# Holding back all but the first loads of an attention and expert layer until x has landed

### What does this kernel compute?

```python
xn = layernorm(x)                        # x: (8, 512, 128), one of the 8 per core
x = x + attn(xn, ...) + ffn(xn, ...)

def attn(x, ...):
    xn = layernorm(x) * gamma + beta     # a second layernorm, of the first one's output
    q, k, val = xn @ Wq + bq, xn @ Wk + bk, xn @ Wv + bv      # 16 heads of 8
    p = pe @ Wpos                        # pe: table of sines and cosines
    AC = einsum(q + u, k)
    BD = relative_shift(einsum(q + v, p))
    return softmax((AC + BD) / sqrt(d)) @ val @ Wf + bf

def ffn(x, ...):                         # router x @ Wr, the best 2 of 8 experts
    for e in range(8):
        x1, x3 = split(x @ W13[e])
        out += cw[:, e] * ((silu(x1) * x3) @ W2[e])
```

### Which lines change?

The table is split into identity and pe, and the projection weights into q (64 KB), k, v and router (132 KB), and p (64 KB). Only x, the identity, the q weights, the masks and the small columns are issued at once. SyncE then waits for x and issues all other loads in the order k/v/router weights, wpt, p weights, pe, trig, enc, experts. ScalarE copies the q weights behind the square roots, as before, and the p weights later, behind the first split of q. TensorE waits for the identity, no longer for the table and the copy of the p weights, ahead of the first turn.

```diff
-            sp.dma_start(tab[:, :], table).then_inc(s["tab_in"], 16)
+            sp.dma_start(idf, table[:, S:S + P]).then_inc(s["idf_in"], 16)
             sp.dma_start(msk[:, :], masks).then_inc(s["cols_in"], 16)
+            sp.wait_ge(s["x_in"], 16)
+            sp.dma_start(wpj[:, 2 * D:], wproj[:, 2 * D:]).then_inc(s["wkv_in"], 16)
             sp.dma_start(wpt[:, :], wpos_t).then_inc(s["wpt_in"], 16)
+            sp.dma_start(wp_sb, wproj[:, 0:D]).then_inc(s["wp_in"], 16)
+            sp.dma_start(pe_sb, table[:, 0:S]).then_inc(s["pe_in"], 16)
             sp.dma_start(trig_sb[:, :], trig).then_inc(s["trig_in"], 16)
             sp.dma_start(enc[:, :, :], encoded).then_inc(s["enc_in"], 16)
             load_expert(0)
...
-            act.dma_start(wpj[:, :], wproj).then_inc(s["wpj_in"], 16)
+            act.dma_start(wq_sb, wproj[:, D:2 * D]).then_inc(s["wq_in"], 16)
             act.dma_start(cols[:, :], colsd).then_inc(s["cols_in"], 16)
...
             act.activation(warm[:, 0:1], eps_c[:, 0:1], ACT.Sqrt)
-            act.wait_ge(s["wpj_in"], 16)
-            four_copies(wp4, wp_sb[:, NT * HD:D], "wp4_made")
             act.wait_ge(s["aggr"], T)
...
+            act.wait_ge(s["wq_in"], 16)
             four_copies(wq4, wq_sb, "wq4_made")
...
+            act.wait_ge(s["wkv_in"], 16)
             four_copies(wk4, wk_sb, "wk4_made")
...
             hold_high(0, "qv")
+            act.wait_ge(s["wp_in"], 16)
+            four_copies(wp4, wp_sb[:, NT * HD:D], "wp4_made")
             hold_high(0, "k")
...
             keep_busy(ac_ps, 14)
-            pe.wait_ge(s["tab_in"], 16)
-            pe.wait_ge(s["wp4_made"], 1)
+            pe.wait_ge(s["idf_in"], 16)
             pe.wait_ge(s["norm2"], 1)
...
             pe.wait_ge(s["wp4_made"], 1)
+            pe.wait_ge(s["pe_in"], 16)
             project_p(2)
```

More of the change, by code:

```diff
@@ L182, in build @@
         k_ps = (pv_ps, y_ps, y_ps, y_ps)
-        names = """x_in wpj_in tab_in cols_in rows_in order_in wf_in wpt_in trig_in enc_in consts_set pad_set ones_set
+        names = """x_in wq_in wkv_in wp_in idf_in pe_in cols_in rows_in order_in wf_in wpt_in trig_in enc_in consts_set pad_set ones_set
             placed_set edge_set zeros_set
```

### What does the profiler show before the change?

One profiled execution on the slowest core, in us unless ns is written; L12 is line 12 of the kernel. 1 busy time (PEld: TensorE's weight loads), 2 busy tenths in 40 slices (PEclk: granted clock), 3 DMA queues, 4 the chain that ended last, 5 costly groups with the idle time before them and its releaser, 6 DMA issues.

```text
span 207.0 us, 4998 instructions; the slowest of 8 cores (202.1 to 207.0 us)
## 1 busy us (share of the span) xinstructions
PE 181.7 (88%) x1741; PEld 121.6 (59%) x1741; DVE 152.9 (74%) x332; ACT 139.8 (68%) x264; POOL 127.5 (62%) x173
## 2 busy tenths in 40 slices
PE   7697989996399999998889899989989999989864
PEld 2243446653276676674477486665667677756653
DVE  0648977878858859867976977777868978779752
ACT  2665464896527966787568776857678956588841
POOL 8555057485633790979893985979895946354300
PEclk9969999999759999999699999999999999999995
DMA  5992032765976464107253617065003250000001
GB/s 124 276 289 89 0 147 60 277 133 161 200 148 206 112 196 136 71 1 253 54 204 105 203 35 263 14 203 185 22 2 127 81 206 0 3 2 0 3 0 51
DMA packets 8175, 24.03 MB, mean 116 GB/s; under 512 B 1176, under 2 KB 4184, under 8 KB 6104
## 3 DMA queue, kind: packets, MB, share of 16 engines
q1 hardware_dynamic: 7864, 23.45, 37.2%
q10 hardware_dynamic: 288, 0.28, 0.6%
HBM read 15.06 MB, written 8.67 MB: 115 GB/s over the span
## 4 chain that ended last, share of the span: by engine, by line
PE 57%; DVE 19%; issue 8%; ACT 7%; POOL 5%; DMA 2%; DVEq 0%; ACTq 0%; POOLq 0%
PE bank L735 11%; PE bank L703 9%; PE bank L688 7%; PE bank L674 6%; PE bank L747 6%; PE bank L716 4%; DVE PTl L966 3%; DVE hb L997 3%; PE bank L659 3%; PE bank L662 3%; DMA acc<-x 2%; ACT hb L532 2%; PE bank L615 2%; PE bank L619 2%; DVE hb L1005 1%
## 5 line engine op out<-in xcount | busy, mean ns | idle before, releaser
L521 ACT ACTIVATE bdr<-bdr,nmax 128x512 f32<-128x512 f32 x64 | 46.2, 722 | 20.7 <-DVE nmax L959 20.4
L966 DVE TENSOR_TENSOR PTl<-bank,PTh 128x512 f16<-128x512 f32 x64 | 43.6, 683 | 2.9 <-ACT PTh L526 2.8
L703 PE MATMUL bank<-tab,bdr 128*128 128x128 f32 x256 | 39.7, 279 | 5.7 <-DVE PTl L966 5.2
L526 ACT ACTIVATE PTh<-bank 128x512 f16<-128x512 f32 x64 | 37.5, 588 | 4.2 <-PE bank L703 4.0
L703 PEld LDWEIGHTS bank<-tab,bdr 128*128 128x128 f32 x256 | 29.5, 143 | 17.7 <-issue 12.8
L735 PE MATMUL bank<-xnT,w 128*128 128x512 f16 (+1 forms) x144 | 36.3, 390 | 2.2 <-DVE placed L921 1.2
L389 POOL TENSOR_SCALAR hh<-hb 128x512 f16<-128x512 f32 (+1 forms) x24 | 14.8, 615 | 27.2 <-DVE hb L1005 26.3
L392 POOL TENSOR_TENSOR hl<-hb,hh 128x512 f16<-128x512 f32 (+1 forms) x24 | 27.8, 1158 | 2.0
L674 PE MATMUL bank<-slot_k,slot_qu 32*128 32x512 f16 x64 | 24.8, 387 | 4.4 <-DVE nmax L959 3.5
L959 DVE CUSTOM_DVE_ANT_0 bdr<-bank,placed 128x512 f32<-128x512 f32 x32 | 22.0, 689 | 8.5 <-PE bank L688 8.0
L959 DVE CUSTOM_DVE_ANT_0 bdr<-bank,bdr 128x512 f32<-128x512 f32 x32 | 21.9, 684 | 4.2 <-PE bank L674 3.9
(11 more groups left out here) (135 smaller groups left out, 332.4 us busy)
## 6 DMA issues: line engine op xcount, KB each, us to landing
scratch<-bdw SPq DMA_DIRECT2D x8, 1026.0 KB, 8.0
bdr<-scratch SPq DMA_DIRECT2D x8, 1024.0 KB, 5.0
wstage<-W SPq DMA_DIRECT2D x8, 344.0 KB
w2stage<-W SPq DMA_DIRECT2D x8, 128.0 KB
trig_sb<-trig SPq DMA_DIRECT2D x1, 640.0 KB, 8.0
enc<-encoded SPq DMA_DIRECT2D x1, 513.0 KB, 10.2
w2stage<-W SPq DMA_DIRECT2D x8, 44.0 KB
tab<-table SPq DMA_DIRECT2D x1, 320.0 KB, 6.6
```

The costliest lines, as they stand in the source:

```text
L521: act.activation(e, e, ACT.Exp, bias=nmax[:, k % GU:k % GU + 1], scale=-1.0).then_inc(s["exp_done"], 1)
L526: act.activation(PTh[:, k % PTR, :], turned_bank(k)[:, :], ACT.Copy).then_inc(s["hi_made"], 1)
L703: mm = pe.transpose(turned_bank(k)[:, c * P:(c + 1) * P], scores_of(k)[:, c * P:(c + 1) * P], idf)
L966: V.tensor_tensor(PTl[:, k % PTR, :], turned_bank(k)[:, :], PTh[:, k % PTR, :], ALU.subtract).then_inc(s["lo_made"], 1)
```

### What were the times without the change?

| | |
|---|---|
| time, median of 3 runs | 211.66 us (209.34 to 218.14) |
| span of the profiled execution | 207.0 us (slowest of 8 cores; the others 202.1 to 206.6) |
| busy, share of the span | PE 88%, DVE 74%, ACT 68%, POOL 62% |
| core 0, 7.3 to 9.0 us | TensorE busy 0.00 us, granted clock 1.00, DMA share 1.07, 348 GB/s |
| core 1, 7.3 to 9.0 us | TensorE busy 0.82 us, granted clock 1.00, DMA share 0.98, 283 GB/s |
| core 0, copy of the k weights (L477) | starts at 10.34 us |
| core 0, first work on wpt (L330) | starts at 10.04 us |
| core 0, projection of p (L612) | starts at 14.78 us |
| core 0, first work on trig (L909) | starts at 16.37 us; the load is issued at 2.57 us and lands 8.0 us later |
| core 0, first work on enc (L688) | starts at 20.56 us; the load is issued at 3.04 us and lands 10.2 us later |

### What was expected?

The prediction took the start to be bound by the landing of x; 1.4 us from x and 1.6 us from projections made 3.0 us, and core spans raised the counted gain to 3.5 to 4, giving 207.7 us (range 205.3 to 210.8).

### Faster or slower?

New time over old: 1.056, so slower.

The changed kernel takes 221.49 us (median of 6 runs, 220.79 to 224.0) against 210.94 us before (6 runs, 209.23 to 218.14). The ratio is 1.056 with a 95% interval of 1.051 to 1.061: it is 5.6% slower.

What follows compares the result with a forecast made beforehand.

Steps and rivals of the forecast that it cites:

- x lands at 4.2 us on core 0, 1.4 us sooner: Start: with about 0.4 MB in flight in place of over 0.8 MB, x lands 1.4 us sooner on core 0.
- The first projections come back to the full clock, for 1.6 us: Core 0's TensorE: an earlier first turn closes the idle gap, so two projections leave clock 0.50, about 1.6 us back.
- The late loads have slack: Held-back loads: trig lands near 12 us, wanted near 13.4; the k weights near 8, wanted near 9.
- The rival that the prediction named: Held-back burst starts 2 to 3 us later; k, p weights and trig late, clock falls in waits: 213.5 us; no separate chance.
- The whole kernel moves forward, loop included, and the slowest core ends near 203 us as core 1 did: Whole kernel: an earlier x moves everything forward; slowest core ends near 203 us, some 4 us less, 3.5 to 4 counted.

Runs made afterwards that it cites:

- all engines put in step: Kernel before, with VectorE starting behind a third buffer fill by GpSimd and 32 products of zeros in place of 14: 224.25 us.
- the light traffic: Changed kernel with trig and all later loads held until the second projection of q is done: 224.83 us on the first chip, 214.02 us on the second.

### Why was the prediction wrong?

The prediction was 207.7 us, about 3.5 to 4 us less than before; the kernel took 221.49 us, over 10 us more. The steps named came to 3.0 us; what was counted beyond them rested on core 1's shorter span, and so on the step that failed.

**The main cause.** The change makes both cores of every pair of neighbours do their first projections at the full clock at the same time, beside a burst of loads of about 300 GB/s per core, and behind it the granted clock of all eight cores goes to 0.81 at about 13 us, which stays its ceiling until about 172 us. With nothing else changed but the products of zeros at the start, 2 in place of 14, so that the first one or two projections run at half the clock, the same kernel took 208.98 us: 12.5 us of it hang on the clock of that stretch. With the projections kept at the full clock but spread by three waits it took 212.18 us, and the clock did not go to 0.81 either.

**x lands at 4.2 us on core 0, 1.4 us sooner: right.** It landed at 4.02 us, 1.6 us sooner.

**The first projections come back to the full clock, for 1.6 us: right.** The first two took 0.86 us each in place of 1.83 and 1.45, and on core 0 the first product of the loop's scores started at 16.5 us in place of 19.8, a lead of 3.3 us where 3.0 were summed.

**The late loads have slack: right for those named.** On core 0 the k weights landed at 6.9 us and were used from 8.7; trig landed at 12.6 us, and its first use at 13.5 waited for TensorE alone. A load that was not named came late: on core 0 GpSimd began to split the first expert's weights at 17.2 us in place of 14.9, since they landed later, and so its add of the bias row ran from 19.5 to 20.8 us, at the same time as a small subtraction on VectorE, which took 1.18 us in place of 0.17 (so on cores 0, 1 and 6; 0.17 on the others). By the scores of the second unit core 0's lead was 2.1 us. This is a small loss, not the outcome. The rival that the prediction named had the k and p weights and trig late, a clock that drops in new waits, and 213.5 us. In the changed kernel none of these loads was late on core 0. A drop to 0.50 did come, but later (22.8 to 29.6 us on core 0), and it took 2.2 us; a level of 0.81 was in neither the forecast nor its rival.

**The whole kernel moves forward, loop included, and the slowest core ends near 203 us as core 1 did: this step failed.** It took core 1's 202.1 us at 0.983 as what every core would do once its x came early. But core 1 had that clock while its neighbour, core 0, was at 0.50 in the stretch of the projections, and it was so in all four pairs: one early, one late. The unequal landing of x was not only a delay of the late core. It also kept the two cores of a pair from projecting at the full clock together. The loop was assumed to run as before; on core 0 it took 192.6 us from the second unit to the end, in place of 181.5, while it started 2.1 us sooner. Of these 11.1 us, 2.2 went in a stretch at 0.50 between 23 and 28 us, and 8.9 behind it, with 0.81 as the ceiling until 173 us.

**How far the cause is shown.** That the time was lost to the clock of 0.81, and that this clock hangs on how the first projections run, is shown: with the changed kernel's loads kept, half the clock in them left 1 of 36 pairs fallen (9 executions) and gaps between them 0 of 8 (2 executions), in place of 24 of 24. What in the projections sets it off is shown less well. That both cores of a pair matter is seen best in one profiled run of the kernel before with all engines put in step: of four pairs, the only one in which both cores projected at 1.00 went to 0.81, and a core with the same work and a half-clocked neighbour did not. But there the die of the fallen pair had three cores at 1.00 and the other die two, so a count of three on a die is a rival that no run here rules out. Nor are projections side by side at the full clock enough whatever their number: with 2 products of zeros in the changed kernel, cores 2 and 3 did three of the four that way, from 11.0 to 13.7 us, and did not fall then. Full clock on all cores is not enough by itself: with 30 products of zeros in the kernel before, TensorE alone being brought together, only 4 of 44 pairs fell (4 of 124 in the kernel before itself). The burst of loads adds to it: on one chip the changed kernel took 16 of 16 pairs down, and with next to no traffic during the projections 2 of 20. It is not always needed: on another chip, on which the changed kernel itself was not run, 12 of 24 pairs fell with the light traffic, all of them on one die, and one core there fell at 13.0 us with its loads at 0 GB/s since 9 us. What sum of TensorE, traffic and other engines sets it off stays open, and so does whether the chip counts a pair or a die.

The Trainium skill, in "TensorE: Matmul & The Clock Gate", section "Seeing it yourself", describes a peak-current limiter that takes a die to 13/16 of the clock once a third core on it runs dense matmuls, and holds it while the load lasts. The measured 0.81 agrees with 13/16 = 0.8125, and so does the holding, for some 160 us. In the kernel before with all engines in step the count fits as well: three cores of the die with the fallen pair projected at 1.00, and two of the other. Three things differ, and the measurement decides. In that same run cores 4 and 5 fell without 6 and 7 on the same die, so what is lowered here is a pair. With 30 products of zeros ahead of dense projections on all eight cores at 1.00, no pair fell in the profiled run. And in the changed kernel the clock rose to 1.00 again at 171 to 174 us with TensorE still busy 13.44 of 14.00 us behind it. The same section says that operands of all zeros don't set it off, which agrees with the run with 30 products of zeros on all cores at once: behind them the clock read 1.00.

### What carries over to other kernels?

Before an early core's span is taken as what all cores can reach, look at what its neighbour does in the same stretch: a lead that rests on the neighbour being slow can't be given to both. When a change brings cores into step at a dense stretch of TensorE, read the granted clock by core first, and count a level of 0.81 for the rest of the kernel among the rivals: here core 0's loop took 11.1 us longer, 8.9 of them behind 28 us at that level. A start that is left at half the clock (here 2 products of zeros in place of 14: 208.98 us) or made less dense (212.18 us) can be worth more than the microseconds that it gives away.

### What did the runs show of the hardware?

- The third level, 0.81, comes and goes with pairs of neighbouring cores: within 0.2 us of each other in the changed kernel (cores 2 and 3 at 12.5 and 12.7 us), and for cores 2 and 3 alone at 147 us in a run with two products of zeros.
- It is held through gaps. In the changed kernel core 0 dropped to 0.50 from 22.8 to 29.6 us and came back to 0.81, not to 1.00. It rose to 1.00 on all cores at 171 to 174 us, with TensorE still busy 13.44 of 14.00 us behind it.
- A load of 256 KB took 2.94 to 3.35 us on every core with little beside it, and 3.34 to 6.40 us with the other loads in flight, in the profiled run with one early and one late core in each pair.
- The clock's column reads 1.00 from the start, though the first products run at half the clock: two products of zeros took 1.03 us together at 1.4 us, and seven of the same took 1.67 us at 16.4 us (core 1, changed kernel with 2 zeros).
